# Graph attention over 8192 rows: half-size groups at both ends, and the adjacency codes made by GpSimd

## What was changed

The groups become nine: 4 tiles, seven times 8, and 4 tiles. ScalarE makes only the codes of group 0 (as before, by `Sign`); GpSimd makes all others, as the byte 56 or 0, by one `tensor_scalar`, and waits for each until the maximum pass of the chunk two before has ended. The finishing of a group is spread between GpSimd's codes at fixed steps. The steps of group g - 1 are spread over the chunks of group g, however many it has, with a lag of two steps. In the prologue the copies of the score rows and the statistics are interleaved with the first chunks, and the sum over entities comes later. Half groups use half of the free size in each step.

```diff
-    GT = 8
+    SIZES = [4] + [8] * 7 + [4]
+    GT = max(SIZES)
-    LAG = 1
+    LAG = 2
-    EDGE_BYTE, BARE_BYTE = 184.0, 56.0
-    SPREAD = 32.0
+    ONE_BYTE, MINUS_BYTE = 56.0, 184.0
+    SPREAD = 16.0
+        def steps_by(q):
+            if q < 0:
+                return 0
+            g = chunks[q][0]
+            return 0 if g == 0 else NJ * (g - 1) + max(0, (q + 1 - first_chunk[g]) * NJ // (NC * SIZES[g]) - LAG)
...
+            def make_code(q):                     # GpSimd
+                g, c, k = chunk_of(q)
+                pool.wait_ge(adj_here[q % NA], 16 * (q // NA + 1))
+                pool.wait_ge(maxed, q - 1)
+                old = NC * g + c - RING
+                if old >= 0:
+                    pool.wait_ge(masked, JC * (old + 1))
+                else:
+                    pool.wait_ge(ln_step, 5)
+                if q == first_chunk[1]:
+                    pool.wait_ge(coded, q)
+                pool.tensor_scalar(codes[:, code_slot(g, c), k, :].bitcast(U8), adj_buf[:, q % NA, :], 0.0, ONE_BYTE,
+                                   ALU.is_gt, ALU.mult).then_inc(coded, 1)
...
+            PLACES = {4: 0, 8: 1, 12: 2, 16: 3, 32: 4, 40: 5, 44: 6, 48: 7, 52: 8, 58: 9}
+            for q in range(first_chunk[1], NQ):
+                make_code(q)
+                g = chunks[q][0]
+                for s in range(steps_by(q - 1), steps_by(q)):
+                    if s // NJ == 0 and s % NJ == 0:
+                        load_rows(0)
+                    if s // NJ > 0 and s % NJ in PLACES:
+                        finish(s // NJ - 1, PLACES[s % NJ])
+                        if PLACES[s % NJ] == 9:
+                            load_rows(s // NJ)
...
+            make_means(0)                         # ScalarE
+            copy_s2(0)
+            copy_s2(1)
             make_code(0)
-            for q in range(NQ + UPG + LAG):
-                if q + 1 < NQ:
+            for q in range(NQ):
+                if q + 1 < first_chunk[1]:
                     make_code(q + 1)
+                if q < 3:
+                    copy_s2(2 * q + 2)
+                    copy_s2(2 * q + 3)
+                    make_means(q + 1)
+                if q == 4:
+                    for k in range(PARTS):
+                        make_squares(k)
+                if q == 5:
+                    make_std()
+                    copy_ent_sums()
...
+                for s in range(steps_by(q - 1), steps_by(q)):
+                    make_weights(s)
+                    later(s)
...
+            for q in range(NQ):                   # VectorE
+                take_max(q)
+                if q < PARTS:
+                    centre(q)
+                    project(q)
+                if q == PARTS + 1:
+                    make_var()
...
+                if q + 1 in first_chunk:
+                    make_shifts(chunks[q][0])
+                for s in range(steps_by(q - 1), steps_by(q)):
+                    make_exponent(s)
+                    later(s)
```

More of the change, by code:

```diff
@@ L31, in graph_attention_kernel @@
     BANK = 512
-    HALVES = GR // BANK
+    FT = BANK // P
     SLOPE = 0.2
@@ L149, in graph_attention_kernel, with width, weight_slot, edge_byte @@
         ROW_STEPS = 6
-        FULL_STEPS = 4
-        ROUNDS = 3
-        def chunk_of(q):
-            return q // UPG, q % UPG // GT, q % GT
+        HALVES = [n // FT for n in SIZES]
+        ROUNDS = [h + 1 for h in HALVES]
+        first_tile, first_half, first_round, first_full = ([0], [0], [0], [0])
+        for n, h in zip(SIZES, HALVES):
+            first_tile.append(first_tile[-1] + n)
+            first_half.append(first_half[-1] + h)
+            first_round.append(first_round[-1] + h + 1)
+            first_full.append(first_full[-1] + h + 2)
+        chunks = [(g, c, k) for g in range(NG) for c in range(NC) for k in range(SIZES[g])]
+        first_chunk = [NC * t for t in first_tile]
+        def steps_by(q):
[3 more added lines that the diff above has]
+            return 0 if g == 0 else NJ * (g - 1) + max(0, (q + 1 - first_chunk[g]) * NJ // (NC * SIZES[g]) - LAG)
+        def width(g):
+            return SIZES[g] * P
+        def weight_slot(s):
+            g = s // NJ
+            h = s // NW % 2 if HALVES[g] == 1 else 0
+            return s % NW, slice(h * BANK, h * BANK + width(g))
+        summed_by, last_user = [], []
+        count, users = 0, {}
+        for s in range(NS):
+            halves = HALVES[s // NJ]
+            n, cols = weight_slot(s)
+            spots = [(n, b) for b in range(cols.start // BANK, cols.stop // BANK)]
+            last_user.append(max([users[b] for b in spots if b in users], default=None))
+            for b in spots:
+                users[b] = s
+            per = 2 if halves == 2 else 4
+            if s % per == 0:
+                count += 1
+            summed_by.append(count)
+        def chunk_of(q):
+            return chunks[q]
+        def edge_byte(g):
+            return MINUS_BYTE if g == 0 else ONE_BYTE
+        def bare_byte(g):
+            return ONE_BYTE if g == 0 else 0.0
         def code_slot(g, c):
@@ L167, in _, with load_x @@
                              ).then_inc(ent_here[k], 16)
-            for k in range(PARTS):
+            def load_x(k):
                 sp.dma_start(x_all[:, k * TP:(k + 1) * TP, :],
@@ L171, in _ @@
                              ).then_inc(x_all_here[k], 16)
+            load_x(0)
             for q in range(NQ):
                 g, c, k = chunk_of(q)
-                t = g * GT + k
+                t = first_tile[g] + k
+                if q == NA:
+                    for n in range(1, PARTS):
+                        load_x(n)
                 if q >= NA:
@@ L189, in wide @@
             def wide(ap, g):
[L190 to L195, removed]
+                return ap[:, first_tile[g]:first_tile[g + 1]].rearrange(
+                    "p (t o) -> p t o", o=1).to_broadcast([P, SIZES[g], F])
+            def make_code(q):
[11 more added lines that the diff above has]
+                                   ALU.is_gt, ALU.mult).then_inc(coded, 1)
@@ L196, in _, with load_rows @@
+            def load_rows(g):
+                rows = slice(first_tile[g] * P, first_tile[g + 1] * P)
                 if g > 0:
                     pool.wait_ge(res_step, 3 * g)
[L198 to L206, removed]
@@ L232, in _ @@
[L232 to L236, removed]
+                pool.dma_start(x_tile[:, 0:SIZES[g], :],
+                               x[rows, :].rearrange("(t p) f -> p t f", p=P)).then_inc(x_here, 16)
@@ new lines, in finish @@
+            def finish(g, part):
+                n = SIZES[g]
+                rows = slice(first_tile[g] * P, first_tile[g + 1] * P)
+                h, neg, xs = h_tile[:, 0:n, :], neg_tile[:, 0:n, :], x_tile[:, 0:n, :]
+                if part == 0:
+                    if g == 0:
+                        pool.wait_ge(ent_sum_copied, 1)
+                        pool.wait_ge(ln_step, 5)
+                    pool.wait_ge(row_step, ROW_STEPS * (g + 1))
+                    if g > 0:
+                        pool.wait_ge(turn_taken, first_round[g])
+                    pool.tensor_tensor(bare_sums[:, 0:n, :],
+                                       ent_sum[:, :].rearrange("p (o f) -> p o f", o=1).to_broadcast([P, n, FA]),
+                                       row_bare[:, g % 2, 0:n].rearrange("p (t o) -> p t o", o=1
+                                                                         ).to_broadcast([P, n, FA]),
+                                       ALU.mult).then_inc(bare_ready, 1)
+                elif part == 1:
+                    pool.wait_ge(x_here, 16 * (g + 1))
+                    if g > 0:
+                        pool.wait_ge(stored, 16 * g)
+                    pool.tensor_tensor(h, xs, wide(rstd, g), ALU.mult).then_inc(h_step, 1)
+                elif part == 2:
+                    pool.wait_ge(h_step, 3 * g + 1)
+                    pool.tensor_tensor(h, h, wide(shift, g), ALU.add).then_inc(h_step, 1)
+                elif part == 3:
+                    pool.wait_ge(h_step, 3 * g + 2)
+                    pool.tensor_scalar(h, h, HIGHEST, 0.0, ALU.min, ALU.max).then_inc(h_step, 1)
+                elif part == 4:
+                    pool.wait_ge(h_step, 3 * g + 3)
+                    pool.wait_ge(y_ready, g + 1)
+                    pool.tensor_tensor(h, h, full_sums[:, 0:n, 0:F], ALU.add).then_inc(res_ready, 1)
+                elif part == 5:
+                    pool.wait_ge(res_ready, g + 1)
+                    pool.wait_ge(neg_ready, g + 1)
+                    pool.tensor_scalar(h, h, HIGHEST, 0.0, ALU.min, ALU.max).then_inc(res_step, 1)
+                elif part == 6:
+                    pool.wait_ge(res_step, 3 * g + 1)
+                    pool.tensor_tensor(h, h, xs, ALU.add).then_inc(res_step, 1)
+                elif part == 7:
+                    pool.wait_ge(res_step, 3 * g + 2)
```

(154 more changed lines are left out.)

205 lines of the change are left out of this document (73 added, 132 removed).

## The program it belongs to

```python
h = jnp.maximum(_layernorm(x, axis=-1), 0.0)
Wh, We = h @ W, entity_embs @ W
scores = (Wh @ a[:64, 0])[:, None] + (We @ a[64:, 0])[None, :]
e = jnp.where(scores > 0, scores, 0.2 * scores)
e = jnp.where(adj > 0, e, -9e15)
attention = jax.nn.softmax(e, axis=1)
out = x + jax.nn.elu(attention @ entity_embs + h)
```

## The kernel as it stood

| | before |
|---|---|
| profiled execution | 1386.9 us, span 1384.7 us |
| VectorE (DVE) busy | 1263.3 us (91%) |
| TensorE (PE) busy | 1090.6 us (79%) |
| ScalarE (ACT) busy | 1109.1 us (80%) |
| GpSimd (POOL) busy | 133.4 us (10%) |
| first operation of GpSimd that follows group 0's shifts | at 158.80 us |
| DMA between 100 and 120 us | 311 GB/s, between 120 and 160 us 316 GB/s |
| GpSimd's addition of a group's sums (L218) | at 680.45, 833.76 and 987.08 us |

### Its profile

How to read it: one execution, slowest core, us unless ns; L and a number is a source line. 1 busy time by engine, 2 the same in 40 slices (tenths; PEclk the granted TensorE clock), 3 DMA queues, 4 the chain that set the end, 5 groups by cost and what they waited for, 6 DMA issues and landing times.

```text
span 1384.7 us, 21550 instructions
## 1 busy us (share of the span) xinstructions
PE 1090.6 (79%) x8684; PEld 444.9 (32%) x8684; DVE 1263.3 (91%) x1194; ACT 1109.1 (80%) x963; POOL 133.4 (10%) x96
## 2 busy tenths in 40 slices
PE   5100288988888888989888888988888888989995
PEld 5100133333333333323333333333333333334331
DVE  5776899999999999999999999999999999986663
ACT  5656688988889888989889888989899888965653
POOL 0000200000030002200040003100040004000301
PEclk9555599999999999999999999999999999999998
DMA  8488766666566666756666666666566566610000
GB/s 183 159 319 315 279 239 220 236 214 214 212 240 231 212 215 213 239 212 233 213 228 240 215 215 224 232 213 229 213 232 240 200 224 230 219 55 1 17 1 8
DMA packets 54996, 278.24 MB, mean 201 GB/s; under 512 B 21104, under 2 KB 21104, under 8 KB 22128
## 3 DMA queue, kind: packets, MB, share of 16 engines
q1 hardware_dynamic: 53616, 272.66, 56.2%
q0 software_dynamic: 1280, 4.20, 1.0%
HBM read 274.74 MB, written 2.10 MB: 200 GB/s over the span
## 4 chain that ended last, share of the span: by engine, by line
DVE 40%; ACT 21%; issue 18%; PE 12%; DMA 6%; DVEq 1%; SPq 1%; POOL 0%; ACTq 0%; POOLq 0%
DVE expo L462 35%; ACT weights L279 15%; PE acc L608 6%; DMA adj_buf<-in_adj 5%; ACT codes L272 3%; PE dens L613 3%; PE masked_ps L595 3%; DVE dump L426 2%; ACT codes L246 1%; DVE chunk_max L426 1%; ACT sumsT L291 1%; DMA codes<-in_x 1%; SPq L165 0%; DVE full_sums L474 0%; DVE s1x L373 0%
## 5 line engine op out<-in xcount | busy, mean ns | idle before, releaser
L279 ACT ACTIVATE weights<-expo,s_cols 128x1024 f32<-128x1024 f32 x512 | 586.5, 1148 | 189.8 <-DVE expo L462 179.5
L462 DVE SCALAR_TENSOR_TENSOR expo<-u_rows,v_cols,masked_ps 128x1024 f32<-128x1024 f32 x512 | 631.1, 1272 | 49.9 <-PE masked_ps L595 49.8
L426 DVE CUSTOM_DVE_ANT_0 dump<-s_rows,codes 128x2048 uint8<-128x2048 bf16 x256 | 591.9, 2313 | 33.1 <-ACT codes L272 32.8
L608 PE MATMUL acc<-weights,ent 128*64 128x512 f32 x2048 | 506.8, 616 | 114.8 <-ACT weights L279 103.8
L272 ACT ACTIVATE codes<-adj_buf 128x2048 fp8e4<-128x2048 int32 x256 | 485.4, 1896 | 48.8 <-DMA adj_buf<-in_adj 48.8
L595 PE MATMUL masked_ps<-shifts,codes 128*128 128x128 bf16 x4096 | 296.2, 221 | 83.3 <-DVE shifts L450 50.2
L595 PEld LDWEIGHTS masked_ps<-shifts,codes 128*128 128x128 fp8e4 x4096 | 233.4, 98 | 291.1 <-DVE expo L462 212.7
L613 PE MATMUL dens<-weights,ones 128*32 128x512 f32 x2048 | 274.1, 607 | 0.0
L608 PEld LDWEIGHTS acc<-weights,ent 128*64 128x64 f32 x2048 | 126.6, 137 | 306.2 <-issue 161.5
L218 POOL TENSOR_TENSOR h_tile<-h_tile,full_sums 128x512 f32<-128x512 f32 x8 | 20.9, 2619 | 946.9 <-DVE full_sums L496 946.9
L613 PEld LDWEIGHTS dens<-weights,ones 128*32 128x32 f32 x2048 | 40.5, 108 | 212.9 <-issue 212.9
(11 more groups left out here) (89 smaller groups left out, 226.9 us busy)
## 6 DMA issues: line engine op xcount, KB each, us to landing
adj_buf<-in_adj SPq DMA_DIRECT2D x256, 1024.0 KB, 4.7
ent<-in_L_gnn_entity_embs SPq DMA_DIRECT2D x4, 512.0 KB, 6.8
codes<-in_x SPq DMA_DIRECT2D x4, 512.0 KB, 7.9
x_tile<-in_x POOLq DMA_DIRECT2D x8, 256.0 KB, 5.7
out<-h_tile POOLq DMA_DIRECT2D x8, 256.0 KB, 5.8
a_sb<-in_L_gnn_a SPq DMA_DIRECT2D x2, 0.2 KB, 2.3
w_sb<-in_L_gnn_W SPq DMA_DIRECT2D x1, 16.0 KB, 1.9
```

What stands on the lines that cost most here:

```text
L279: nc.scalar.activation(weights[:, s % NW, :], expo[:, s % NZ, :], ACT.Exp, bias=s2_cols[:, s % NJ:s % NJ + 1]).then_inc(weights_ready, 1)
L426: dve.tensor_tensor_reduce(out=dump[:, q % 2, :], in0=s2_rows[:, c * CH:(c + 1) * CH], in1=codes[:, code_slot(g, c), k, :].bitcast(U8), sc ...
L462: dve.scalar_tensor_tensor(out=expo[:, s % NZ, :], in0=u_rows[:, g % 2, :], scalar=v_cols[:, j:j + 1], in1=masked_ps[:, s % 2, :], op0=ALU ...
L608: pe.matmul(acc[odd * F:(odd + 1) * F, h * BANK:(h + 1) * BANK], ent[:, j + odd, 0:F], weights[:, (s + odd) % NW, h * BANK:(h + 1) * BANK] ...
```

## Forecast, written ahead of the run

VectorE was taken as the limit, at 4.6 us a chunk, with GpSimd's work delaying its maximum passes. The sum 97 + 150 + 158 + 5 x 163 + 137 + 72 + 13 = 1442 us became 1430 us, range 1360 to 1500.

## Timing with the edit

Run time went up by 46.6%.

The changed kernel takes 2031.87 us (median of 4 runs, 2031.1 to 2034.58) against 1386.12 us before: the ratio is 1.4663, with a 95% interval of 1.4637 to 1.4688. It is slower by 646 us. The way was forecast, the size was not: 1430 us with a range of 1360 to 1500.

What follows compares the result with a forecast made beforehand.

Steps and rivals of the forecast that it cites:

- By length a code of 2048 elements takes about 2.2 us: GpSimd's code instruction: about 2.2 us, so started 0.15 us after a maximum pass it just fits beside two full exponent passes.
- a full group 163 us: Groups 2 to 7: finishing operations (8.7 us) and DMA issues (1.9 us) mostly delay maximum passes, about 163 us against 153.
- The strongest way to the other side: Finishing and group 1's codes hide after all: stages of 120 and 6 x 150 us, whole about 1340 us; faster 0.18.
- VectorE is the limit: From 520 to 1240 us, where the change acts, VectorE is busy 713 of 720 us and bounds the kernel.
- ScalarE's relief gives nothing: ScalarE is not the limit where the change acts, so taking the codes off it gains nothing there.
- its cycle of 4.6 us: VectorE's chunk: one maximum pass of about 2.28 us and two exponent passes of 1.23 us, 4.6 us undisturbed.
- GpSimd and the maximum pass get in each other's way: The two exclude each other: 512 elements on GpSimd take 2.54 us instead of 0.62, a maximum pass stretches to 3.04.
- 4.7 and 150: Group 1, beside two half exponent passes (1.3 us): the code does not fit, 4.7 us a chunk, 150 us the stage.
- the small groups give something: Prologue with 16 chunks ends near 97 us, not 160; last group's TensorE time falls from 134 to about 72 us.
- the terms of the sum without GpSimd's costs: Whole kernel with codes on ScalarE: 97 + 118 + 6 x 152 + 137 + 72 + 13 = 1349 us.
- 137 + 72 + 13: End of the kernel: last full group 137 us beside 16 chunks, halved last group 72 us, and 13 us more in the sum.

## Afterwards

### Why the way was right and the size wrong

**The main cause.** The kernel became 646 us slower because GpSimd's code instruction, a `tensor_scalar` of is_gt and mult over 128 x 2048 elements, takes 7.08 us, more than the 4.6 us that VectorE needs for a chunk. GpSimd became the engine that sets the rate: 240 codes are 1699 us of the 2030, back to back. With the pair mult and add, which gives the same bytes, and no other edit, the instruction took 1.91 us and the kernel 1412.58 us: 619 of the 646 us are this one instruction's length. That the way was right is not luck: at this length, near the 2.2 us of the forecast, the kernel is slower by 27 us, where 44 had been forecast (1430 against 1386).

**The step that failed: "By length a code of 2048 elements takes about 2.2 us."** From this length the forecast had the codes fit beside two exponent passes, so that VectorE would go on setting the rate. The term was taken from GpSimd's finishing operations (0.62 us for 512 elements) and scaled by the number of elements. The row that it came from was a mult and add; others like it were min and max. The code is is_gt and mult. With seven forms of the instruction in one kernel, is_gt and mult took 7.1 us and min and max 1.89 us, each from int32 as from float32, and a single mult from int32 5.36 us; at 512 elements is_gt and mult took 1.92 us, three times the 0.62 us. So the scaling with length was about right, within one pair of operations, and the price of another pair was more than three times as high. The forecast gave a full group 163 us, VectorE's time with some delay; it takes 243.5 us, GpSimd's time: 32 codes of 7.08 us are 227 us, and the finishing, its two DMA issues and one wait are the other 17.

The Trainium skill, in its GPSIMD Engine Reference, section 4.1 (Engine selection), calls GpSimd's elementwise add, multiply and maximum with one input roughly line-rate. The 1.89 us of min and max agree (0.92 ns an element); the 5.36 us of a single mult (2.62 ns an element) do not, nor would the 7.08 us of is_gt and mult (3.46 ns), and the measurement decides.

**The range had no room for this.** The strongest way to the other side was thought through (the whole faster, about 1340 us), but a longer instruction, the widest unknown of the sum, got no share: no row of the profile showed this pair of operations, and a term that 240 instructions multiply was taken as known. One microsecond more in it, past the 4.6 us of a chunk, is 240 us.

**That VectorE is the limit, and ScalarE's relief gives nothing: right before the change, and no longer the question after.** The forecast's 2.28 and 1.23 us are undisturbed lengths; the rows that it names give means of 2.31 and 1.27 us, which overlap a little, and its cycle of 4.6 us holds. Of VectorE's 1941.1 busy us after the change, about a third are waits inside its instructions: the same 1269 instructions take 1271.6 us with the codes on ScalarE. So busy time here is not only time in which an engine executes. With the maximum passes of eight groups left out, VectorE's busy time fell from 1941 to 898 us and the kernel only from 2032 to 2001 us, and the code instruction stayed at 7.09 us.

**That GpSimd and the maximum pass get in each other's way: right, with sizes somewhat smaller than I took.** With the code at 1.91 us (mult and add), the stage of the first full group took 4.19 us a chunk in its even part (120.50 to 124.69 us) and 138 us in all, where 4.7 and 150 had been forecast: the code is 0.3 us shorter than the forecast's, and it lengthened the pass by 0.66 us, not by its whole length beyond the exponent passes. A full group took 158.6 to 159.0 us, where 163 had been forecast, and 153.3 to 154.6 us with the codes on ScalarE. The maximum passes alone are 40 us longer in sum (631.5 against 591.6 us), of the 52 us between these two kernels. The Trainium skill, GPSIMD Engine Reference, section 8 (Key points), says that GpSimd shares its SBUF interfaces with VectorE and contends with VectorE instructions that run in a 2-port mode or have two SBUF inputs. The traces agree for two inputs: the maximum pass, with two inputs in SBUF, was stretched (2.31 to 4.57 us in the mean), and the exponent pass, which has one of its inputs in PSUM, was not (1.27 us in every one of these kernels). VectorE's small `tensor_scalar` operations, with one tensor input, were stretched too (0.23 to 6.73 us); no run shows which mode they ran in.

**That the small groups give something: right, less than thought.** With the codes put back on ScalarE and all the rest of the change kept, the kernel took 1360.88 us, 24.6 us under the kernel before (ratio 0.9822, 0.9801 to 0.9843); the terms of the sum without GpSimd's costs gave 1349 us. The prologue ended at 93.2 us there and at 94.7 us with mult and add, near the forecast (97); in the changed kernel it ended at 105.8 us, since VectorE's last small operations of it waited for the first two codes. From the shifts of the last full group to the end it took 233 us, where 137 + 72 + 13 = 222 had been forecast; why is not shown. Even at 1.91 us a code, GpSimd gives 52 us back (1412.58 less 1360.88), twice what the groups gain: here the codes are better off on ScalarE, which had room for them (83% busy, with VectorE at 94%).

**What stays open.** Why a pair of mult and add costs less than a mult alone on GpSimd is not shown by these runs; only that it does.

### What to carry to other kernels

Before work is moved to another engine, find a row with the same operations there, not only the same size: on GpSimd the pair of operations of a `tensor_scalar` moved its length from 1.9 to 7.1 us. Where an instruction runs once in each pass of the main loop, its price can outweigh the other doubts of the sum (here one microsecond in it, past the loop's other limit, is 240 us), so the range must have room for it. When two engines both look full, look for an instruction that has grown without more work: here the engine whose instruction grew was waiting, and the other set the rate.

### What the runs showed of the hardware that was not expected

- On GpSimd, one `tensor_scalar` over 128 x 2048 elements took 7.08 us for is_gt and mult, 5.36 us for mult alone, 1.91 us for mult and add and 1.89 us for min and max. For is_gt and mult and for min and max, reading int32 or float32 made no difference that shows.
- Small VectorE operations wait as well. While GpSimd's first codes ran, four of VectorE's 128 x 4 operations on row maxima took 2.4 to 6.7 us in the kernel after, and 0.16 to 0.23 us where ScalarE made the codes. The timeline of the kernel after:

```profile
91.21 14.49 POOL L258 TENSOR_SCALAR codes<-adj_buf 128x2048 uint8<-128x2048 int32 x2 [89.47 <-DMA adj_buf<-in_adj]
...
91.93 6.73 DVE L557 TENSOR_SCALAR row_max<-code_max,s_scale 128x4 f32<-128x4 f32 x1
95.98 2.69 DVE L559 TENSOR_SCALAR row_bare<-code_max 128x4 f32<-128x4 f32 x1
98.72 4.41 DVE L562 TENSOR_TENSOR row_lin<-row_max,s1x 128x4 f32<-128x4 f32 x1
103.16 0.16 DVE L564 SCALAR_TENSOR_TENSOR row_top<-row_max,row_lin 128x4 f32<-128x4 f32 x1
103.36 2.37 DVE L569 TENSOR_SCALAR row_shift<-row_top,big 128x4 f32<-128x4 f32 x1
```

- For the maximum pass, with its two inputs in SBUF, the exclusion is not for the whole of a long instruction. In the middle of the run four codes back to back took 28.26 us from 700.02, so the second of them ran from about 707.1 to 714.1 us. The pass recorded from 708.98 ended by 713.7, before that code did, and the code was no longer for it. If the last 2.28 us of the pass's 4.74 are its own work, it began some 4.4 us after the code's start, an estimate from these rows. A pass that began 5.6 us after a code's start (1806.09 us) kept its 2.28 us. A `tensor_scalar` of VectorE was held longer: the two codes above end at 105.70 us, and the one that starts at 103.36, some 4.9 us after the second code's start, ended with them at 105.73. Why the two kinds differ is not shown.
